# The second and third group's turn of the normalised rows, one unit of matmuls later in each engine's order

### Which function is being tuned?

```python
# second layer, condition: adapter of the row's language, then a normalisation
h = relu(x @ W1[lang] + b1[lang]);  x1 = x + h @ W2[lang] + b2[lang]
n = layernorm(x1) * gamma[lang] + beta[lang]          # x2 in the kernel
# second layer, experts: top 2 of 8 by softmax
xn = layernorm(n) * gamma + beta                       # n2 before gamma, beta
probs = softmax(xn @ gate_w);  w, idx = top_k(probs, 2);  w = w / w.sum()
out = x + n + sum_over_chosen_e(w_e * (gelu(xn @ w1_e + b1_e) @ w2_e + b2_e))
```

### What does the change do?

For groups 1 and 2, positions in the table `MID` are raised: the turn of the normalised rows (`nT`, four transposes on TensorE) by 0.9 unit, and what follows it by 0.5 to 0.8: ScalarE's copy with gamma and beta (`xn`), the gate's product (`lg`) and VectorE's copy of it (`d`), the turn back to rows (`nb`) and its split into a high and a low half (`hi`, `lo`), the choice of experts (`top`), the exponential (`e`) and the rank in the sort (`rank`, from which the scatter's position follows). No instruction is added or taken out. The adapter, both normalisations (`n2` is the second), the turn of x2 (`x2T`), the weights (`w`, `cT`) and the offset of the scatter behind the rank stay.

```diff
 MID = {
     "h": 1.6, "act_h": 1.5, "xa": 3.1, "stats": 3.6, "rstd": 4.4, "s1": 4.6, "s2": 5.6, "stats2": 6.7, "rstd2": 7.6,
-    "n2": 8.9, "nT": 10.3, "xn": 10.0, "nb": 11.65, "hi": 11.3, "lo": 12.6, "lg": 11.6, "d": 11.2, "top": 11.4,
-    "rank": 12.8, "e": 13.0, "w": 16.6, "x2T": 12.9, "x2a": 13.2, "cT": 20.5, "scatter": 2.0,
+    "n2": 8.9, "nT": 11.2, "xn": 10.7, "nb": 12.45, "hi": 12.1, "lo": 13.2, "lg": 12.4, "d": 11.9, "top": 12.1,
+    "rank": 13.5, "e": 13.7, "w": 16.6, "x2T": 12.9, "x2a": 13.2, "cT": 20.5, "scatter": 2.0,
 }
```

### What did one profiled run look like?

The page is one execution under the profiler, slowest core; times in us unless marked ns, Lnnn a source line. Parts: engine busy times, 40 slices in busy tenths (PEclk is TensorE's granted clock), DMA queues, the critical chain, the costliest instruction groups (busy, mean ns, idle before and its releaser), DMA issues. The chain is left out here.

```text
span 354.9 us, 7112 instructions
## 1 busy us (share of the span) xinstructions
PE 339.5 (96%) x2105; PEld 195.5 (55%) x2106; DVE 241.4 (68%) x728; ACT 238.3 (67%) x424; POOL 166.3 (47%) x167
## 2 busy tenths in 40 slices
PE   8889999999999999999989989989998999998994
PEld 5566653444444445455454445437897998543441
DVE  0355637877755676988888668347699897365774
ACT  1585566777777775767867747747687888765661
POOL 5499998200002764626866856810023500177720
PEclk9999999999999999999999999989999999999999
DMA  7649932520007656325553300131243322552321
GB/s 210 214 105 416 400 126 74 162 81 2 0 8 197 154 143 151 70 89 102 178 142 115 78 21 24 41 89 32 77 127 110 111 64 71 136 144 83 83 52 59
DMA packets 47232, 40.27 MB, mean 113 GB/s; under 512 B 7011, under 2 KB 41427, under 8 KB 47067
## 3 DMA queue, kind: packets, MB, share of 16 engines
q1 hardware_dynamic: 44600, 35.99, 35.2%
q0 software_dynamic: 1568, 3.18, 3.3%
q10 hardware_dynamic: 1026, 0.65, 0.6%
HBM read 28.14 MB, written 11.67 MB: 112 GB/s over the span
## 5 line engine op out<-in xcount | busy, mean ns | idle before, releaser
L725 DVE SCALAR_TENSOR_TENSOR l<-bank,h 128x512 f16<-128x512 f32 x118 | 80.3, 683 | 20.3 <-ACT h L713 18.1
L701 ACT ACTIVATE bank<-bank,b1f 128x512 f32<-128x512 f32 x80 | 52.9, 661 | 57.0 <-PE bank L618 56.9
L667 PE MATMUL bank<-h,w 128*128 128x512 f32 x160 | 82.6, 598 | 0.0
L794 POOL TENSOR_TENSOR acc<-acc,tmp 128x512 f32<-128x512 f32 x32 | 42.4, 1325 | 70.5 <-DVE tmp L772 58.7
L713 ACT ACTIVATE h<-bank 128x512 f16<-128x512 f32 x108 | 64.2, 595 | 3.7 <-PE bank L657 1.2
L701 ACT ACTIVATE h<-bank,b1f 128x512 f32<-128x512 f32 x80 | 54.9, 687 | 6.4 <-PE bank L618 5.4
L616 PE MATMUL bank<-xh,whl 128*128 128x512 f16 x128 | 48.6, 380 | 0.9 <-DVE l L725 0.6
L617 PE MATMUL bank<-xl,whl 128*128 128x512 f16 x128 | 48.6, 379 | 0.0
L618 PE MATMUL bank<-xh,whl 128*128 128x512 f16 x128 | 48.6, 379 | 0.0
L694 ACT ACTIVATE bank<-bank,b1f 128x256 f32<-128x256 f32 x76 | 30.8, 443 | 15.5 <-PE bank L595 13.3
L1895 POOL DMA_INDIRECT whl<-sorted_out,idx x24 | 23.2, 967 | 31.5 <-PE bank L667 24.4
(11 more groups left out here) (220 smaller groups left out, 657.1 us busy)
## 6 DMA issues: line engine op xcount, KB each, us to landing
Gs<-gates SPq DMA_DIRECT2D x40, 256.0 KB, 5.0
wraw<-in_w SPq DMA_DIRECT2D x16, 512.0 KB, 4.0
sorted_in<-zer SPq DMA_DIRECT2D x14, 448.0 KB, 6.1
wraw<-sorted_in SPq DMA_DIRECT2D x19, 128.0 KB, 2.2
sorted_out<-yo SPq DMA_DIRECT2D x19, 128.0 KB, 1.8
first<-in_xtm SPq DMA_DIRECT2D x1, 1024.0 KB, 8.4
mg<-in_gbc SPq DMA_DIRECT2D x8, 128.0 KB
w<-in_w SPq DMA_DIRECT2D x8, 128.0 KB, 2.3
```

The costliest lines, as they stand in the source:

```text
L667: pe.matmul(o[:, :], w2[:, e, j * 128:j * 128 + 128], h32[:, nfull[u] % NH, :], start=(c == 0), stop=(c == 3))\
L701: act.activation(o, bank[u % 4][:, :], ACT.Gelu if layer else ACT.Gelu_apprx_tanh, bias=b1f[layer][:, e * 4 + c:e * 4 + c + 1], scale=1.0 ...
L725: dve.scalar_tensor_tensor(l16[:, slot(u), :], bank[u % 4][:, :], HS, h16[:, slot(u), :], ALU.mult, ALU.subtract).then_inc(s_lo, 1)
L794: eng.tensor_tensor(a, a, tmp[:, i % NTMP, :], ALU.add).then_inc(s_acc, 1)
```

### How fast was the old version?

| | |
|---|---|
| median of 3 runs | 356.56 us (355.7 to 357.98) |
| the profiled execution's own time | 356.69 us |
| its span, first to last instruction | 354.9 us |
| granted TensorE clock, mean | 0.995 |
| TensorE matmuls busy | 339.5 us (96%) |
| VectorE busy | 241.4 us (68%) |
| ScalarE busy | 238.3 us (67%) |
| GpSimd busy | 166.3 us (47%) |

### Faster or slower?

Run time went down by 0.89%.

The changed kernel takes 353.47 us (median of 12 runs, 351.69 to 355.03), the kernel before 356.5 us (12 runs, 354.94 to 357.98). The ratio is 0.9911, with a 95% interval from 0.9891 to 0.993: 3.2 us less, between 2.5 and 3.9 (3.0 us by the two medians).

What follows compares the result with a forecast made beforehand. The prediction took TensorE, busy 96% of the span, as the bound: at most 2.2 us of waits for the rows, less an estimated 0.6 us coming back, a net gain of 1.6 us. It forecast 355.0 us, between 353.5 and 356.7.

Steps and rivals of the forecast that it cites:

- the time would stay within 1% of the kernel before: Whole kernel: a time within 1% of the kernel before, chance 0.85; faster by over 1% 0.09, slower by over 1% 0.06.
- TensorE is the bound, and the moved unit covers the waits for the rows: Turns of groups 1 and 2: TensorE busy 96%; one unit's matmul pair, 1.3 us, covers waits of 1.29 and 0.9 us.
- These waits are worth at most 2.2 us, and that is the ceiling: TensorE's idle time before the turns of groups 1 and 2: 2.2 us in all, the most the change can gain.
- 0.6 us comes back, because VectorE runs late and TensorE will wait for its low halves: Behind group 1: little VectorE slack, so TensorE waits for low halves; 0.6 us estimated off the gain, later scatter included.
- The scatter starts later, and TensorE may wait at the first tile: First tile load, after the last scatter: TensorE 2 us sooner would wait there; strongest adverse case about 1 us later, 357.6 us.
- What follows the turn must move along: Steps behind the turn in groups 1 and 2: taken as given that they move later with it; no size stated.

### Why the prediction came out too small

The main cause: TensorE sets the pace here, and in the 56.05 us of the first layer's last 32 units it stood still for 3.60 us in four places, counted from the starts of its matmuls. The change puts one split unit of matmuls (1.3 us) ahead of the two places where TensorE waited for the normalised rows, and of the 3.60 us 0.68 us is left; the stretch shrinks to 53.12 us, 2.93 us less, and the median by 3.0 us (356.5 to 353.47). The prediction had 355.0 us, a gain of 1.6 us, and a range down to 353.5; the measured median lies 0.03 us below that range, with nearly twice the gain. That the time would stay within 1% of the kernel before (0.85) held: it fell by 0.9%.

- *TensorE is the bound, and the moved unit covers the waits for the rows.* Right. The wait ahead of group 1's turn is gone (1.45 us late before, 0.18 after). With the scatters held in their old order, group 2's 1.12 us go too.
- *These waits are worth at most 2.2 us, and that is the ceiling.* Too low. The 2.2 us are the idle times as the profile prints them, 1.29 and 0.96. They count from the modelled end of the matmul before; by starts TensorE came 1.45 and 1.12 us late, 2.57 us. And a ceiling on one kind of wait is none on the change: it moved other instructions too.
- *0.6 us comes back, because VectorE runs late and TensorE will wait for its low halves.* This is the step that failed, in its sign: where the sum has 0.6 us off, the runs have about 0.5 us more gain. A low half is VectorE's part of a unit's hidden piece, and TensorE can't use that piece's PSUM bank again until it is written. TensorE had already lost 1.03 us to low halves in this stretch (0.24 and 0.79 us), and the change took both away. VectorE's wait for the gate's product grew from 2.2 to 2.6 us only, and no wait of TensorE followed from it. The prediction had read the wait for the gate's product as a sign that VectorE was the tight engine; 0.4 us more of it cost TensorE nothing.
- *The scatter starts later, and TensorE may wait at the first tile.* It did not: the last scatter and the first tile load came 2.1 us earlier, since the units before them had become shorter, and the two short waits at the tiles kept their lengths (0.45 and 0.58 us before, 0.46 and 0.59 us after). What the later scatter did do had not been looked at. GpSimd serves both the scatters of group 1 and the reciprocal roots of group 2's normalisations, and one scatter changed its place with the first root. With only the scatters moved, the low half's wait of 0.63 us vanished and the stretch got 0.44 us shorter; with all but the scatters moved, that wait stood there as before, 0.63 us, yet the stretch was 2.67 us shorter than before, only 0.26 us longer than in the changed kernel. For in the changed kernel the scatter delays the second root instead, and the turn of group 2 waits 0.50 us for the rows.
- *What follows the turn must move along*: the prediction took this as given, and the runs show its price. With the turn alone moved the kernel took 355.65 us against 356.05, no measurable gain: the gate's product stood directly behind the turn and waited 1.04 us for ScalarE's copy, twice. With only the rank put back the stretch lost 1.11 us again: by the changed order the rank's product takes the PSUM bank of the turn of x2, and it waited for ScalarE's copy of that turn.

So the sum, from the prediction's side, is: 2.2 us, plus 0.2 for the true length of the two waits (2.57 less the 0.18 that remain at group 1's turn make 2.4), minus nothing in place of 0.6, plus 0.24 for the first low half, plus 0.26 net for the scatters: 2.9 us. The first low half's 0.24 us went because the rank's two VectorE instructions stood ahead of it before and stand behind it now: they put it 0.32 us later against TensorE, of which 0.08 us were to spare. That is read from the two traces; the run made for it, with the rank alone put back, held TensorE elsewhere and could not show it. All these sums rest on one trace of each kernel; the timed runs show the whole gain, not its parts.

### What carries over to other kernels?

Where one engine is the bound, list all of its waits in the stretch that a change reorders, by start to start, and ask of each whether the new order moves its releaser; a change that aims at one wait also moves those whose releasers hang on the positions it shifts. When a step is moved later, move its consumers by as much as the engine between them needs, or the wait only changes its name; and where buffers are dealt out by position, see whose buffer a moved step takes now. And follow the engine at the back of the chain: a sparing on GpSimd that ends ahead of another instruction of the same chain is given back one step on.

### What did the runs show of the hardware?

GpSimd's small operations stretch beside a large one of VectorE. In the changed kernel the scaling ahead of the root (L1435) took 1.08 us at 197.12, and 0.22 to 0.26 us at its other places in the stretch; from 196.90 to 198.11 VectorE ran an operation on 1024 columns with two inputs in SBUF:

```profile
196.90 1.21 DVE L951 SCALAR_TENSOR_TENSOR first<-wraw,first 128x1024 f16<-128x1024 f32 x1
```

In the kernel before, the same operation of VectorE began at 199.00, and the scatter's instruction at 199.04 took 2.00 us where five of the group's eight took 0.96 to 1.03. The Trainium skill ("SBUF — State Buffer", SBUF: two separate sides) says that the port pair which VectorE and GpSimd share is held for a whole instruction, against a GpSimd operation that reads SBUF also by a VectorE one with two SBUF inputs. The 1.08 us agree with that: the scaling ended at 198.20, just behind VectorE's operation. So does a root in the kernel with the scatters moved alone, which took 2.03 us in place of 1.04; it began at 199.27, 0.08 us after the same operation of VectorE (199.19, 1.21 us). The trace shows the other way round too: in the kernel before, GpSimd's addition ran from 186.10 to 187.36, and VectorE's operation, begun at 186.27, took 2.17 us in place of 1.21 and ended 1.09 us behind it. The scatters follow the same pattern: the one at 199.04, one at 192.33 beside VectorE's operation from 191.70 to 192.91, and one in the kernel with the scatters put back, at 197.34 beside an operation from 196.86 to 198.07, took 2.00, 1.42 and 1.56 us, and all three ended 0.83 us behind VectorE's operation. No run moved that operation alone.
